# The first stage of a graph-and-FFN kernel: features loaded in three parts, node ranges read from the destination list, the general schedule moved into the general branch

### What is the reference?

```python
# x (6250, 256); src, dst (100000,), sorted by dst; edge_attr_50 (100000, 50); edge_weight (100000,)
def _L0_gnn_ref(h, edge_index, edge_weight, edge_attr, aw_W, aw_b, m1_W, m1_b, m2_W, m2_b, o1_W, o1_b, o2_W, o2_b):
    h1 = h @ aw_W + aw_b
    C = 0.5 * (jnp.cos(edge_weight * (PI / CUTOFF)) + 1.0)
    Wf = ssp(ssp(edge_attr @ m1_W + m1_b) @ m2_W + m2_b) * C[:, None]
    msg = h1[src] * Wf
    agg = jax.ops.segment_sum(msg, dst, num_segments=n_nodes)
    return ssp(agg @ o1_W + o1_b) @ o2_W + o2_b
x = x + _L0_gnn_ref(_layernorm(x), ...)
x = x + _L0_ffn_ref(_layernorm(x)[None], ...)[0]     # top-k gated FFN
x = x + _L1_gnn_ref(_layernorm(x), L1_gnn_W, edge_index)
x = x + _L1_ffn_ref(_layernorm(x)[None], ...)[0]     # routed experts
```

### Which lines change?

`X` is loaded in three parts of 15, 20 and 15 tiles, with a semaphore each, and the statistics of each part are taken just before the node tiles that need them: part 0 ahead of the loop, parts 1 and 2 inside it, after two and seven of its turns. The edge lists are loaded in 112 and 13 rows each, and the shifted copy of the destination list shrinks to one column. The first and last destination of each group are read from the input list at once, and `windows(0)` runs before the node loop. The counting by destination and the general schedule move to the general branch of stage 1. ScalarE makes ten of the 50 counts by source ahead of the loop and four in each of the ten turns. It also clears `XT`, which GpSimd did; GpSimd copies the edge records, which VectorE did. SyncE signals the end of stage 0 and goes on without waiting for the others.

```diff
+CHUNKS = ((0, 15), (15, 35), (35, 50))
+SPLIT = 112
+EARLY_COUNTS = 10
...
+        def phase_end(eng, k, stay=True):
             if k in (2, 3, 4):
                 eng.drain().then_inc(s_middle, 1)
             else:
                 n = k + 1 if k < 2 else k - 2
                 eng.drain().then_inc(s_phase, 1)
-                eng.wait_ge(s_phase, 5 * n)
+                if stay:
+                    eng.wait_ge(s_phase, 5 * n)
...
-            eng.wait_ge(s_big, 1)
             two = lambda a: a.rearrange("(p c) -> p c", c=COLS)
-            eng.dma_start(dst_i, two(dst)).then_inc(s_edges, 16)
-            eng.dma_start(src_i, two(src)).then_inc(s_edges, 16)
-            eng.dma_start(nxt_i[0:ROWS - 1, :], two(dst[1:1 + (ROWS - 1) * COLS])).then_inc(s_edges, 16)
-            eng.dma_start(nxt_i[ROWS - 1:ROWS, 0:COLS - 1],
-                          dst[1 + (ROWS - 1) * COLS:E].rearrange("(p c) -> p c", p=1)).then_inc(s_edges, 16)
-            eng.dma_start(ew, two(edge_weight)).then_inc(s_edges, 16)
-            eng.dma_start(X[:, 0:FULL, :], x[0:FULL * P, :].rearrange("(t p) f -> p t f", p=P)).then_inc(s_x, 16)
-            eng.wait_ge(s_zero, 2)
-            eng.dma_start(X[0:TAIL, FULL, :], x[FULL * P:N, :]).then_inc(s_x, 16)
-            eng.wait_ge(s_zero, 5)
+            for v, a in ((dst_i, dst), (src_i, src), (ew, edge_weight)):
+                for part in (slice(0, SPLIT), slice(SPLIT, ROWS)):
+                    eng.dma_start(v[part, :], two(a)[part, :]).then_inc(s_edges, 16)
+            eng.wait_ge(s_zero, 1)
+            eng.dma_start(nxt_i[0:ROWS - 1, 0:1], two(dst)[1:ROWS, 0:1]).then_inc(s_edges, 16)
+            def load_x(k):
+                lo, hi = CHUNKS[k][0], min(CHUNKS[k][1], FULL)
+                eng.dma_start(X[:, lo:hi, :], x[lo * P:hi * P, :].rearrange("(t p) f -> p t f", p=P)).then_inc(s_x[k], 16)
+            load_x(0)
+            whole = dst[0:(NT - 1) * SUP].rearrange("(e t s) -> e t s", e=1, s=SUP)
+            point = lambda a: a.rearrange("(e n) -> e n", e=1)
+            eng.dma_start(ends[:, 0, 0:NT - 1], whole[:, :, 0]).then_inc(s_win, 16)
+            eng.dma_start(ends[:, 1, 0:NT - 1], whole[:, :, SUP - 1]).then_inc(s_win, 16)
+            eng.dma_start(ends[:, 0, NT - 1:NT], point(dst[(NT - 1) * SUP:(NT - 1) * SUP + 1])).then_inc(s_win, 16)
+            eng.dma_start(ends[:, 1, NT - 1:NT], point(dst[E - 1:E])).then_inc(s_win, 16)
+            for k in range(1, len(CHUNKS)):
+                load_x(k)
+            eng.wait_ge(s_zero, 3)
+            eng.dma_start(X[0:TAIL, FULL, :], x[FULL * P:N, :]).then_inc(s_x[-1], 16)
+            eng.wait_ge(s_zero, 6)
...
-            load_ends(rec_d, 1)
-            phase_end(eng, 0)
+            eng.wait_ge(s_wfirst, 1)
+            phase_end(eng, 0, stay=False)
...
-            eng.memset(XT[:, :, :], 0.0).then_inc(s_zero, 1)
             eng.memset(attrT[:, :, :], 1.0).then_inc(s_const, 1)
-            eng.wait_ge(s_recs, 2)
-            eng.wait_ge(s_flag, 1)
-            unsorted = eng.value_load(flag_i[0:1, 0:1], min_val=0, max_val=1)
-            with eng.If(unsorted > 0):
+            eng.wait_ge(s_const, 10)
+            eng.memset(R[96:P, 8192:8192 + 3 * COLS], 0.0).then_inc(s_gl, 1)
+            eng.wait_ge(s_gl, 2)
+            eng.memset(rankc, 0.0).then_inc(s_gl, 1)
+            eng.wait_ge(s_gl, 3)
+            eng.wait_ge(s_edges, 16 * 7)
+            eng.tensor_copy(rec[:, :, 0], src_i).then_inc(s_gl, 1)
+            eng.tensor_copy(rec[:, :, 1], dst_i).then_inc(s_gl, 1)
+            eng.wait_ge(s_gl, 5)
+            eng.wait_ge(s_recs, 3)
+            eng.dma_start(rec_d[0:E, :].rearrange("(p c) k -> p c k", c=COLS), rec).then_inc(s_perm, 16)
+            eng.wait_ge(s_perm, 16)
+            eng.sem_inc(s_order, 1)
+            phase_end(eng, 0)
...
+            eng.wait_ge(s_const, 7)
+            for k in range(2):
+                eng.activation(XT[:, k, :].rearrange("p (a n) -> p a n", n=TILES),
+                               zero50[:, :].unsqueeze(1).to_broadcast([P, P, TILES]), ACT.Copy)
...
+            def count_one(b, junk):
+                eng.activation(junk, src_hi, ACT.Sign, scale=-1.0, bias=rs[0:ROWS, bass.ds(b, 1)],
+                               accum_out=cnt[0:ROWS, 1, bass.ds(b, 1)]).then_inc(s_cos, 1)
             def count_src(j, u):
-                for n in range(2 if j == 0 else 1):
-                    b = u * 5 + (j + (n if j == 0 else 1))
-                    eng.wait_ge(s_cos, b + 1)
-                    eng.activation(rankc, src_hi, ACT.Sign, scale=-1.0, bias=rs[0:ROWS, bass.ds(b, 1)],
-                                   accum_out=cnt[0:ROWS, 1, bass.ds(b, 1)]).then_inc(s_cos, 1)
-            root(1)
-            transposed(p1, lambda t, a: xT[:, a, :, :], "mm", fills=((0, TILES // 5, count_src, None),))
+                b = u * NSET + (EARLY_COUNTS + j)
+                eng.wait_ge(s_cos, b)
+                count_one(b, (scanc, maskc)[j % 2])
+            for b in range(EARLY_COUNTS):
+                if b > 1:
+                    eng.wait_ge(s_cos, b)
+                count_one(b, (scanc, maskc)[b % 2])
+            root(1, slice(*CHUNKS[0]))
+            transposed(p1, lambda t, a: xT[:, a, :, :], "mm",
+                       fills=((0, 2, count_src, lambda: root(2, slice(*CHUNKS[1]))),
+                              (2, 7, count_src, lambda: root(3, slice(*CHUNKS[2]))),
+                              (7, (TILES - EARLY_COUNTS) // NSET, count_src, None)))
...
-            count_edges()
-            schedule(1)
-            def cast_first(k):
-                eng.wait_ge(s_wfirst, k + 1)
-                eng.matmul(bank[6][:, 0:NT], ones[0:1, :], first_f, start=True, stop=True).then_inc(s_wcast, 1)
-            cast_first(0)
+            count_edges(1)
...
+                eng.wait_ge(s_win, 64 + 48 * k)
...
+            windows(0)
+            eng.wait_ge(s_gl, 2)
             eng.wait_ge(s_cos, 1)
             chain(eng.tensor_scalar(recf[:, :, 2], tmpc, 0.5, 0.5, ALU.mult, ALU.add))
             eng.sem_inc(s_recs, 1)
-            eng.wait_ge(s_tot, 1)
-            chain(eng.tensor_scalar(flag_i[:, 0:1], bank[7][:, 0:1], 0.5, None, ALU.is_gt))
-            eng.sem_inc(s_flag, 1)
-            def first_of(row, k):
+            eng.wait_ge(s_wcast, 1)
+            chain(eng.tensor_scalar(nbase[:, 0:NT], bank[5][:, 0:NT], -1.0, None, ALU.mult))
+            chain(eng.tensor_copy(blk_i[0:1, 0:NT], first_f))
+            chain(eng.memset(tmpc, 0.0))
...
+            def statistics(turn, tiles=slice(0, TILES), roots=len(CHUNKS) - 1):
+                eng.wait_ge(s_stat, TILES * (turn - 1) + tiles.stop)
+                combine(tiles)
+                eng.wait_ge(s_rstd, turn + roots)
+                chain(eng.tensor_tensor(rstd[:, tiles], rstd[:, tiles], valid[:, tiles], ALU.mult))
...
-            eng.wait_ge(s_x, 32)
-            measure_all()
-            statistics(1)
+            def statistics_of(k):
+                lo, hi = CHUNKS[k]
+                eng.wait_ge(s_x[k], 16 if k < len(CHUNKS) - 1 else 32)
+                for t in range(lo, hi):
+                    measure(t, tile_of_x(t), s_stat)
+                statistics(1, slice(lo, hi), k)
...
-            node_tiles(p1, s_h[0], finish1, fills=((0, TILES // 5, count_dst, None),))
-            eng.wait_ge(s_cnts, TILES + 1)
...
-            chain(eng.tensor_copy(tot[:, :, :], bank[0][:, 0:128].rearrange("p (k t) -> p k t", k=2)[:, :, 0:TILES]))
-            schedule(0, 1)
...
+            chain(eng.tensor_copy(tot[:, 1, :], bank[0][:, 64:64 + TILES]))
+            places_begin(chain, 1, 256)
+            phase_end(eng, 0)
...
+            def schedule_edges():
+                eng.sem_inc(s_cnts, 1)
+                dense = Chain(eng, s_dvu)
+                dense(eng.tensor_scalar(nxt_i, dst_i, 7, None, ALU.logical_shift_right))
+                dense(eng.tensor_copy(dst_hi, nxt_i))
                 with eng.Fori(0, TILES) as b:
+                    count_dst(b)
+                eng.wait_ge(s_cnts, TILES + 1)
+                eng.sem_inc(s_cnt, 1)
+                eng.wait_ge(s_tot, 3)
+                dense(eng.tensor_copy(tot[:, 0, :], bank[0][:, 0:TILES]))
+                schedule(dense, 0, 1)
...
             def arithmetic1(count, narrow):
+                if narrow:
+                    eng.sem_inc(s_mq, 1)
+                else:
+                    schedule_edges()
```

More of the change, by code:

```diff
@@ L257, in gnn_ffn_kernel @@
         s_edges = sem("s_edges")
-        s_big = sem("s_big")
-        s_x = sem("s_x")
+        s_x = [sem(f"s_part{k}") for k in range(len(CHUNKS))]
         s_w = sem("s_w")
@@ L279, in gnn_ffn_kernel @@
         s_win, s_wfirst, s_wcast = (sem("s_" + n) for n in ("win", "wfirst", "wcast"))
-        s_narrow = [sem(f"s_narrow{k}") for k in range(2)]
+        s_narrow = sem("s_narrow")
         s_rec2 = [sem(f"s_rec2{k}") for k in range(LSET)]
@@ L303, in gnn_ffn_kernel @@
```

(185 more changed lines are left out.)

15 lines of the change are left out of this document (2 added, 13 removed).

### What does the profiler show before the change?

One profiled execution on the slowest core, in us unless ns is written; L12 is line 12 of the kernel. 1 busy time (PEld: TensorE's weight loads), 2 busy tenths in 40 slices (PEclk: granted clock), 3 DMA queues, 4 the chain that ended last, 5 costly groups with the idle time before them and its releaser, 6 DMA issues. The chain is left out here.

```text
span 3885.9 us, 77527 instructions
## 1 busy us (share of the span) xinstructions
PE 3291.4 (85%) x18554; PEld 2791.8 (72%) x18554; DVE 2506.2 (64%) x6608; ACT 1569.3 (40%) x3665; POOL 2400.8 (62%) x2437
## 2 busy tenths in 40 slices
PE   2599999999999999986699982777777777748997
PEld 1399999999999999974588861555555555527886
DVE  7789988888888777777422241566666666662345
ACT  2566666666666666645588841000000000012332
POOL 1055567777777777667777776777777777750000
PEclk9899999999999999996799986999999999978999
DMA  4133333333333333301000011333333333300000
GB/s 121 54 87 84 83 85 83 85 82 86 85 84 85 87 84 84 86 23 27 2 1 1 1 45 28 103 105 104 105 105 105 104 105 105 104 24 25 19 19 28
DMA packets 329243, 265.47 MB, mean 68 GB/s; under 512 B 247988, under 2 KB 277745, under 8 KB 329061
## 3 DMA queue, kind: packets, MB, share of 16 engines
q0 software_dynamic: 100816, 207.58, 19.0%
q1 hardware_dynamic: 222974, 52.96, 6.8%
q10 hardware_dynamic: 5396, 4.32, 0.4%
HBM read 242.08 MB, written 21.99 MB: 68 GB/s over the span
## 5 line engine op out<-in xcount | busy, mean ns | idle before, releaser
L572 POOL DMA_INDIRECT W<-h,erec x1564 | 1521.8, 973 | 772.1 <-issue 374.6
L1044 PE MATMUL bank<-W 128*128 128x256 f32 x3128 | 780.5, 393 | 219.6 <-DMA W<-h,erec 215.9
L1044 PEld LDWEIGHTS bank<-W 128*128 128x128 f32 x3128 | 565.1, 190 | 435.9 <-issue 353.1
L918 PE MATMUL bank<-m_sb,W 128*128 128x256 f32 x3128 | 739.0, 379 | 0.0
L577 POOL DMA_INDIRECT rec_s<-R x541 | 555.8, 1027 | 164.9 <-issue 164.9
L918 PEld LDWEIGHTS bank<-m_sb,W 128*128 128x128 f32 x3128 | 594.3, 190 | 77.3
L1561 DVE SCALAR_TENSOR_TENSOR X<-bank,rs,X 128x256 f32 x782 | 342.3, 479 | 364.9 <-PE bank L1044 364.0
L661 ACT ACTIVATE st<-st (+3 forms) x11 | 2.4, 222 | 1120.6 <-DVEq L1177 1120.5
L705 ACT ACTIVATE W<-bank 128x512 f32<-128x512 f32 x391 | 233.5, 597 | 526.4 <-PE bank L918 514.3
L929 PEld LDWEIGHTS bank<-W 128*128 128x128 f32 x3128 | 410.5, 191 | 21.6 <-DVE W L1330 1.5
L1302 DVE SCALAR_TENSOR_TENSOR W<-W,bank 128x512 f32<-128x512 f32 x391 | 266.6, 682 | 237.6 <-ACT W L708 231.9
(11 more groups left out here) (282 smaller groups left out, 3957.2 us busy)
## 6 DMA issues: line engine op xcount, KB each, us to landing
W<-h,erec POOLq DMA_INDIRECT x1564
attr<-in_edge_attr SPq DMA_DIRECT2D x390, 50.0 KB, 1.8
h<-W SPq DMA_DIRECT2D x100, 128.0 KB, 1.7
rec_s<-R POOLq DMA_INDIRECT x541
erec<-rec_d SPq DMA_DIRECT2D x391, 3.0 KB
erec<-rec_s SPq DMA_DIRECT2D x391, 3.0 KB, 1.7
X<-in_x SPq DMA_DIRECT2D x1, 6144.0 KB
out_x<-W SPq DMA_DIRECT2D x24, 256.0 KB, 2.1
```

What stands on the lines that cost most here:

```text
L572: eng.indirect_dma_start(out=Gt[:, a % GSET, g, :], out_offset=None, in_=table[:, :], in_offset=where).then_inc(s_out[a % GSET], 16)
L918: ins = eng.matmul(bank[4 + b][:, g * H:(g + 1) * H], S1[:, b, k, g * P:(g + 1) * P], m2_sb[:, k, :], start=False, stop=(k == 1 and g == G ...
L1044: ins = eng.matmul(bank[b][:, j * H:(j + 1) * H], hot, Gt[:, a % GSET, g, :], start=(g == 0), stop=(g == GRP - 1))
```

### What were the times without the change?

| what | value |
|---|---|
| median of 3 runs | 3884.19 us (3882.82 to 3885.22) |
| profiled execution: its own time, its span | 3887.96 us, 3885.9 us |
| busy share of the span | PE 85%, PEld 72%, DVE 64%, ACT 40%, POOL 62% |
| stretch 100 to 120 us: busy us | PE 13.07, DVE 19.68, ACT 14.60 |
| stretch 180 to 200 us: busy us | PE 7.25, DVE 6.45, ACT 4.06 |
| stretch 300 to 400 us: busy us | PE 100.00, DVE 92.59, ACT 62.82 |
| granted TensorE clock in 80 to 100, 100 to 120, 300 to 400 us | 0.83, 1.00, 1.00 |

### What was predicted before the run?

The prediction took the serial stage 0 chain, all on the path before stage 1, as what the change shortens: 21 + 10 + 21.5 = 52.5 us off 3884.2 us gives 3831.7 us, predicted as 3832 us, range 3818 to 3847.

### Faster or slower?

Faster: a run takes 1.5% less time than it did.

The changed kernel takes 3823.93 us (median of 4 runs, 3822.73 to 3824.69) against 3883.53 us before (4 runs, 3882.82 to 3885.22). The ratio is 0.9846, with a 95% interval of 0.9829 to 0.9863: 59.6 us less.

A forecast was written before the change was run, and what follows sets the result against it.

The forecast's parts named there:

- the three pieces: Savings on the stage 0 chain: 21 us ahead of the node loop, 10 us in it, 21.5 us after it.
- the first piece: Ahead of the node loop: its start moves from 71.45 us to 50 us, 21 us earlier.
- features and node ranges should be there at about 30 us: Ahead of the node loop: loads VectorE needs would have arrived at about 30 us, for a loop start at 50 us.
- The 20 us put behind that moment: Ahead of the loop: 4.9 us of statistics for 15 tiles, some 15 us of choice, small operations, bias work and root.
- 18 us for those statistics: In the loop: statistics of 35 tiles, 11.5 us, about 18 us with two rounds of small operations and roots.
- 3 us for the lower clock: In the loop: some time at the lower TensorE clock lifts the loop from 84 to 87 us.
- 66 us for the bare tiles: In the loop: source count plus copy on ScalarE, 1.33 us a tile, about 66 us for 50 tiles.
- ScalarE then sets the pace: In the loop: with destination counts off VectorE, ScalarE's count and copy bound each tile at 1.33 us.
- the first edge loads as already in: After the loop: the first edge loads would have arrived already, within the about 4 us that remain.
- The total and the small operations: After the loop: one total and three small operations stay, with the last store, in about 4 us.
- its 4 us: After the loop: about 4 us would remain of 25.5 us before stage 1, 21.5 us less.
- The feared way to a loss: Ahead of the loop: some 780 range numbers landing at 90 us instead of 30 give 3892 us; slower had chance 0.02.

### Why was the prediction right, and which of its terms were mis-sized?

**The main cause.** The kernel became 59.6 us faster (3883.5 to 3823.9 us) because the serial first stage became shorter: stage 1 starts at 129.82 us instead of 193.77 us, and everything from there on takes the same 3692 us in both traces. Within that stage the gain is work and waiting that left the path, not overlap from the parts: 31.3 us ahead of the node loop, 11.8 us in it, 20.8 us behind it. The first two hide a move: with all statistics taken ahead of the loop, it started 16.2 us later and was 23.1 us shorter. Without this move 15.1 us are left ahead of the loop, of which 14.7 us are edge lists that VectorE can use earlier, and 34.9 us in it. The latter are the counts by destination gone from VectorE, the largest piece: put back alone, they made the kernel 33.2 us slower. The forecast, 3832 us with a range of 3818 to 3847 us, had the sign, the three pieces and about the size of two; the measured time lies in the range although the first piece was 10 us too small.

**Ahead of the loop: right in kind, 10 us too small.** The forecast put the loop's start at 50 us, 21 us earlier; it was 40.14 us, 31.3 us earlier. The step that was mis-sized is the arrival, "features and node ranges should be there at about 30 us": the ranges were there at 21.23 us. The 20 us put behind that moment were nearly right (18.9 us measured). The early arrival has a cause that the forecast did not use. Before, VectorE got the edge lists at 26.32 us, after at 11.59 us. With the lists loaded in whole transfers of 125 rows again, and nothing else undone, it got them at 18.63 us, the loop started at 46.48 us, and the kernel took 3829.5 us instead of 3823.9. So half of those 14.7 us come from cutting 125 rows into 112 and 13. The 16 DMA engines were busy 0.98 of the time from 1 to 11 us with the cut and 0.71 without it. The Trainium skill, "DMA: Bandwidth & Descriptors", section "Why a DMA increments its semaphore by 16 and not by 1", says that a transfer goes over the largest number of DMA engines, up to 16, that divides the slowest dimension of both its sides; by this rule an estimate is 5 engines for 125 rows, 16 for 112 and 13 for 13. The trace agrees in direction, with 7.0 us and those busy shares; no run here counts the engines of one transfer. The other half was not taken apart. It holds the shifted copy of 387 KB that is gone, the order of the loads, and a change that the forecast left out: before, GpSimd filled `XT` from 5.37 to 16.21 us, beside it one VectorE operation took 10.75 us that takes 0.29 us after the change, and VectorE was free for the edges only at 19.88 us. With that fill on ScalarE, and a fill of 2.06 us of VectorE's own given to GpSimd, it is free at 8.53 us. Before, this cost nothing, as the edges came later than 19.88 us; by these times it would have cost some 8 us once they came at 11.59 us, but no run tried it.

**In the loop: the sum was right, 87 us forecast and 85.0 measured, but in part two errors cancelled.** It rests on two opposite moves. Taking the 50 counts by destination off VectorE is what pays: with them put back, the loop took 120.2 us and the kernel 3857.1 us, 33.2 us more. Putting the statistics of 35 tiles inside costs: with all statistics ahead of the loop, the loop took 61.95 us instead of 85.01, and although it started 16.2 us later, the kernel took 3818.35 us, 5.6 us less. The forecast had 18 us for those statistics and 3 us for the lower clock; together they cost 23.1 us. It had 66 us for the bare tiles, as the sum of a count (0.955 us) and a copy (0.376 us) on ScalarE, 1.33 us a tile; the bare loop took 62 us. In the steady stretch a pair takes 1.21 us, as each of the two begins before the one ahead of it is over, and TensorE is as full as ScalarE (19.90 and 20.00 of 20 us with the statistics ahead). "ScalarE then sets the pace" was only half of it.

**Behind the loop: the size was right, one of its steps was not.** 21.5 us were forecast and 20.8 measured (25.48 to 4.67 us). But the forecast took the first edge loads as already in. They are issued at 127.94 us, and TensorE waits for the first until 129.82 us: 1.9 us that the forecast put at nothing. The total and the small operations, which it counted, end at 127.47 us, ahead of the issue, and so cost nothing. That 4.67 us came out near its 4 us is in part luck. With the general schedule and the broadcast put back in every case, the stretch was 16.3 us and the kernel took 3833.7 us, 9.7 us more. So the schedule and the broadcast cost 11.6 us of the 20.8. The remaining 9.2 us were not taken apart by a run. In the trace of before they hold two fills (1.7 us with their gap), the small operations on the ranges (2.4 us), an idle gap of VectorE at the branch on the order of the edges (1.6 us), and the issue of the first edge loads, which SyncE no longer holds back until all engines are done. The read-back of the ranges is not among them: SyncE issued it from 170.09 us on, and VectorE used the ranges at 184.87 us without an idle gap before it.

**The feared way to a loss did not come.** The 780 single numbers of the ranges, fetched between the first and the second part of the features, were there at 21.23 us, where 90 us would have been needed to undo the gain.

**What the forecast did not ask.** It took the three-part scheme as a source of gain because fewer statistics stand ahead of the loop. Those statistics are VectorE work either way, and in the loop the other engines run out of work behind them. The features were no reason: VectorE had no idle time before the statistics of any part, also when all 50 tiles were measured from 32.34 us on. Whether loading the features in one transfer would do as well wasn't tried.

### What carries over to other kernels?

Work is worth moving between "ahead of a loop" and "inside it" only if the loop has a place for it: in this one each block of statistics on VectorE left TensorE and ScalarE without work, and moving 16 us ahead of the loop made the loop 23 us shorter. Look first for work that the branch taken never uses (here 52 us of counts and some 10 us of schedule), and for large fills that run beside another engine's first operations. And cut row counts so that transfers are spread evenly: 125 rows as 112 and 13 was worth some 5 us here.

### What did the runs show of the hardware?

- A stop in the node loop is paid again after it. In the changed kernel VectorE is at statistics from 58.19 to 67.30 us and from 94.11 to 101.50 us, and TensorE has nothing to do for most of it. The tiles before take 1.17 us each, and two tiles after each block 2.0 to 2.1 us. In stretches of 2 us the granted clock is still 1.00 from 58 to 60 us, with TensorE idle since 58.0 us, then 0.54 and 0.50, the lower of TensorE's two levels (1.2 of 2.4 GHz), and it is 1.00 again from 74 us on, after TensorE worked without a gap from 68 us. The Trainium skill, "TensorE: Matmul & The Clock Gate", Part 1, says that the slow state is the default and that activity releases it; inside the loop the trace agrees, with 0.50 while TensorE stood idle and 1.00 after it had worked.
- Ahead of the first change of the clock a row's granted clock does not tell the pace. In the changed kernel the 128x256 products of 41 to 47 us took 0.58 us on average and those of 76 to 78 us 0.38 us, and both stretches have 1.00; at 0.50 (62 to 73 us) they took 0.65 us. With the statistics ahead of the loop the first products took 0.61 us as well, from 57 to 62.5 us, and 0.38 us from then on.
- When this first slow stretch ends differs between kernels that are the same up to there. In the kernel with the schedule put back, the loop's first part, up to the second part's statistics, took 16.57 us (40.68 to 57.25) against 18.05 us in the changed kernel (40.14 to 58.19), and the whole loop 82.4 against 85.0 us. Differences of 2 to 3 us between such kernels say nothing by themselves.
- An operation on VectorE can take many times longer beside a fill on GpSimd. Before, one of 128x128 took 10.75 us, from 5.53 us on, while GpSimd filled `XT` (10.84 us, from 5.37 us on); the next of the same shape took 0.29 us.
- Two instructions in a row on ScalarE overlap a little: the counts of the changed kernel start at 46.83, 48.04 and 49.25 us, 1.21 us apart with a copy between them, though the two last 0.96 and 0.37 us and the read of the count's sum 0.19 us more. Durations added up per engine are an upper bound.
